# A graph attention layer with a mixture of experts: second layernorm begun beside the projection, and a sort that gives nodes before weights

### What is the reference?

```python
x = x + gnn(layernorm(x), adj, Wks, Wqs, Wvs, Wo)   # softmax(q k / 8 - 1e16 (1 - adj)) v Wo, summed over heads
x = x + ffn(layernorm(x))
# ffn: gate_weights = softmax(relu(xf @ gw1 + gb1) @ gw2 + gb2)
#      top_w, top_idx = top_k(gate_weights, 2); top_w = softmax(top_w)
#      out = sum over e of combine[:, e] * (gelu(xf @ we1[e] + be1[e]) @ we2[e] + be2[e])
```

### What was edited?

In `project` the weights are loaded ahead of x, the statistics and moments are taken of 10 tiles first and of the other 16 beside the first chunks, and GpSimd splits the weights ahead of its memsets. In `attend` the first row of maxima may start before the mask pieces are all converted; the weights of the output projection and of the gate join the pieces that GpSimd splits. In `mix` those weights are loaded ready; the moments are taken of 14 tiles inside the projection's loop, and the first four chunks are centred and split there; GpSimd stores the normalised rows that the sync engine stored; the attention's turned input lies in the space of the experts' second weights and has 8 buffers. The sort counts the picks earlier, and one map of nodes comes before one of weights. The last sums wait for both of their inputs at once.

```diff
+FIRST_TILES, OTHER_TILES = slice(0, 2 * LOADS[0][1]), slice(2 * LOADS[0][1], TILES)
...
-TURNED = 6
+TURNED = 8
...
+SMALL = AT * D + KT * P + E
+W_PIECE = -(-(E * EXPERT + SMALL) // (CHUNKS * H))
...
+EARLY = 7
+EARLY_TILES, LATE_TILES = slice(0, 2 * EARLY), slice(2 * EARLY, TILES)
...
+    def stats_of(self, v, t):
+        v.bn_stats(self.stats[:, t, :], self.src[:, t, :]).then_inc(self.s["stats"], 1)
+
+    def variance(self, v, n, tiles):
...
+
+    def reciprocal_deviation(self, v, n, tiles):
+        s, work = self.s, self.work[:, :, tiles]
+        v.wait_ge(s["std"], n + 1)
+        v.reciprocal(work[:, 1, :], self.std[:, tiles]).then_inc(s["chain"], 1)
...
+        if self.rows_stored and c >= self.buffers:
+            a.wait_ge(self.rows_stored[r], 16 * (c // self.buffers))
         a.activation(self.xh[:, r], self.xn[:, i], ACT.Copy).then_inc(self.s["xh"], 1)
...
+            sp.dma_start(wqk32, w_qk).then_inc(w_loaded, 16)
+            sp.dma_start(wv32, w_v).then_inc(w_loaded, 16)
             for (first, end), loaded in zip(LOADS, x_loaded):
                 tiles = slice(2 * first, 2 * end)
                 sp.dma_start(x_all[:, tiles, :], x.rearrange("(t p) d -> p t d", p=P)[:, tiles, :]).then_inc(loaded, 16)
-            sp.dma_start(wqk32, w_qk).then_inc(w_loaded, 16)
-            sp.dma_start(wv32, w_v).then_inc(w_loaded, 16)
...
+            g.wait_ge(w_hi, 1)
+            g.tensor_tensor(wqk[:, LO], wqk32, wqk[:, HI], ALU.subtract).then_inc(w_lo, 1)
+            g.wait_ge(w_hi, 2)
+            g.tensor_tensor(wv[:, LO], wv32, wv[:, HI], ALU.subtract).then_inc(w_lo, 1)
...
-            g.wait_ge(w_hi, 1)
-            g.tensor_tensor(wqk[:, LO], wqk32, wqk[:, HI], ALU.subtract).then_inc(w_lo, 1)
-            g.tensor_tensor(wv[:, LO], wv32, wv[:, HI], ALU.subtract).then_inc(w_lo, 1)
...
-            normal.moments_of(v, list(zip(LOADS, x_loaded)))
+            v.wait_ge(x_loaded[0], 16)
+            for t in range(TILES)[FIRST_TILES]:
+                normal.stats_of(v, t)
+            normal.variance(v, 0, FIRST_TILES)
+            normal.reciprocal_deviation(v, 0, FIRST_TILES)
+            v.sem_inc(norm["xl"], 2)
             v.sem_inc(qk_free, 2)
...
+                if c == 2:
+                    normal.reciprocal_deviation(v, 1, OTHER_TILES)
                 for pair in range(PAIRS):
+                    if c < 2:
+                        v.wait_ge(x_loaded[c + 1], 16)
+                        for t in range(2 * LOADS[c + 1][0], 2 * LOADS[c + 1][1])[pair::PAIRS]:
+                            normal.stats_of(v, t)
+                        if (c, pair) == (1, PAIRS - 1):
+                            normal.variance(v, 1, OTHER_TILES)
...
-            for pair in range(1, PAIRS):
-                load_q(0, 0, pair)
             for i in range(H // 2):
 
                 sp.wait_ge(piece_done, 2 * (i + 1))
                 sp.dma_start(spare[:, 2 * i * PIECE:2 * (i + 1) * PIECE].rearrange("p (k n) -> p k n", k=2),
                              adj_t[2 * i:2 * i + 2].rearrange("k p n -> p k n")).then_inc(turned_in[i], 16)
+            sp.wait_ge(q_in, 32)
+            for pair in range(1, PAIRS):
+                load_q(0, 0, pair)
...
+            a.sem_inc(row_done, 2)
...
-            a.sem_inc(row_done, 2)
...
+            pe.wait_ge(piece_done, 2 * H)
...
-        smallw = sb("smallw", [P, 2, AT * D + KT * P + E], F16)
+        smallw = sb("smallw", [P, 2, SMALL], F16)
...
-        attT_in = xT_or_facts[:, 0:TURNED * 2 * AT * C].rearrange("p (s a n) -> p s a n", s=TURNED, n=C)
+        attT_in = w2[:, :, :, :, :].rearrange("p a e k n -> p (a e k n)")[:, 0:TURNED * 2 * AT * C].rearrange(
+            "p (s a n) -> p s a n", s=TURNED, n=C)
...
+            normal.begin(sp)
...
+            for c in range(CHUNKS):
+                normal.turn(sp, c, c % 2)
...
+            for c in range(CHUNKS):
+                g.wait_ge(norm["xl"], c + 3)
+                g.dma_start(xn_dram[bass.ds(c * C, C)].rearrange("(u p) n -> p u n", p=P),
+                            rows[:, c % ROWS].rearrange("p u a d -> p u (a d)")).then_inc(rows_stored[c % ROWS], 16)
...
-            v.wait_ge(small_hi, 1)
-            v.tensor_tensor(smallw[:, LO, :], small32[:, :], smallw[:, HI, :], ALU.subtract).then_inc(small_lo, 1)
-
...
-            normal.moments_of(v, [])
+                    if t == EARLY_TILES.stop - 1:
+                        normal.variance(v, 0, EARLY_TILES)
+                        normal.reciprocal_deviation(v, 0, EARLY_TILES)
+                        v.sem_inc(norm["xl"], 2)
+                    c, part = divmod(t - EARLY_TILES.stop, 2)
+                    if 0 <= c < ROWS:
+                        (normal.centre, normal.low)[part](v, c, c % 2)
+            normal.variance(v, 1, LATE_TILES)
+            normal.reciprocal_deviation(v, 1, LATE_TILES)
...
-            over_ahead(v, (lambda c, i: normal.centre(v, c, i), lambda c, i: normal.low(v, c, i)), relu_low, ROWS)
+            over_ahead(v, (lambda c, i: normal.centre(v, c, i), lambda c, i: normal.low(v, c, i)), relu_low, ROWS, ROWS)
...
+            v.wait_ge(tables_in, 16)
+            link(v.tensor_scalar(pick16[:, :, :], rank[:, :, :], TOP - 0.5, None, ALU.is_lt))
+            v.sem_inc(pick_done, 1)
...
-                link(v.tensor_tensor(product[:, :, :], picked[:, :, :], comb[:, :, :], ALU.mult))
-                link(v.tensor_reduce(weight[:, at], product[:, :, :], AX, ALU.add))
-            link(v.tensor_scalar(weight_hl[:, HI], weight[:, :], 1.0, None, ALU.mult))
-            link(v.tensor_tensor(weight_hl[:, LO], weight[:, :], weight_hl[:, HI], ALU.subtract))
...
-            for part in (HI, LO):
-                link(v.tensor_tensor(facts[:, :, 2 + part], is_block[:, :, :],
-                                     weight_hl[:, part].unsqueeze(2).to_broadcast([P, USES, BLOCKS]), ALU.mult))
             v.sem_inc(sorted_done, 1)
...
+            facts_ps = map_ps[0].rearrange("p (a b) -> p a b", a=2)
...
+            for k in range(TOP):
+                at = slice(k * TILES, (k + 1) * TILES)
+                link(v.tensor_scalar(picked[:, :, :], rank[:, :, :], float(k), None, ALU.is_equal))
+                link(v.tensor_tensor(product[:, :, :], picked[:, :, :], comb[:, :, :], ALU.mult))
+                link(v.tensor_reduce(weight[:, at], product[:, :, :], AX, ALU.add))
+            link(v.tensor_scalar(weight_hl[:, HI], weight[:, :], 1.0, None, ALU.mult))
+            link(v.tensor_tensor(weight_hl[:, LO], weight[:, :], weight_hl[:, HI], ALU.subtract))
+            for part in (HI, LO):
+                link(v.tensor_tensor(facts[:, :, 2 + part], is_block[:, :, :],
+                                     weight_hl[:, part].unsqueeze(2).to_broadcast([P, USES, BLOCKS]), ALU.mult))
+            v.sem_inc(sorted_done, 1)
...
+            low_half(0, 0)
+            v.wait_ge(mapped, 2)
+            weights_ps = map_ps[1].rearrange("p (a b) -> p a b", a=2)
+            link(v.tensor_scalar(node[:, 2], weights_ps[:, HI], 1.0, None, ALU.mult))
+            link(v.tensor_tensor(block_weight[:, :], node[:, 2], weights_ps[:, LO], ALU.add))
             v.sem_inc(biased_done, 2)
-            low_half(0, 0)
             over_blocks(v, blocks)
...
-            a.dma_start(small32[:, 0:AT * D].rearrange("p (k n) -> p k n", k=AT), w_o).then_inc(small_in, 16)
-            a.dma_start(small32[:, AT * D:AT * D + KT * P].rearrange("p (k n) -> p k n", k=KT), gw1).then_inc(small_in, 16)
-            a.dma_start(small32[:, AT * D + KT * P:], gw2).then_inc(small_in, 16)
+            a.dma_start(smallw[:, :, :], w_dram[:, :, E * EXPERT:E * EXPERT + SMALL]).then_inc(small_in, 16)
...
-            a.wait_ge(small_in, 48)
-            a.activation(smallw[:, HI, :], small32[:, :], ACT.Copy).then_inc(small_hi, 1)
...
+            normal.deviation(a, 0, EARLY_TILES)
+            for c in range(ROWS):
+                normal.high(a, c, c % 2)
+            normal.deviation(a, 1, LATE_TILES)
...
             a.wait_ge(experts_done, 1)
+            a.wait_ge(sorted_done, 2)
...
-            pe.wait_ge(small_lo, 1)
+            pe.wait_ge(small_in, 16)
...
+            pe.wait_ge(x1_done, TILES)
...
-            pe.wait_ge(sorted_done, 1)
-            for j in range(TOP * TILES):
-                last = pe.matmul(map_ps, is_row[:, j, :], facts[:, j].rearrange("p a b -> p (a b)"), start=(j == 0),
-                                 stop=(j == TOP * TILES - 1))
-            last.then_inc(mapped, 1)
+            def map_facts(half):
+                pe.wait_ge(sorted_done, half + 1)
+                for j in range(TOP * TILES):
+                    last = pe.matmul(map_ps[half], is_row[:, j, :],
+                                     facts[:, j, 2 * half:2 * half + 2].rearrange("p a b -> p (a b)"), start=(j == 0),
+                                     stop=(j == TOP * TILES - 1))
+                last.then_inc(mapped, 1)
+
+            map_facts(0)
...
+            map_facts(1)
...
```

(114 more changed lines are left out.)

### Where does the old version spend its time?

One profiled execution on the slowest core, in us unless ns is written; L12 is line 12 of the kernel. 1 busy time (PEld: TensorE's weight loads), 2 busy tenths in 40 slices (PEclk: granted clock), 3 DMA queues, 4 the chain that ended last, 5 costly groups with the idle time before them and its releaser, 6 DMA issues. The chain is left out here.

```text
span 2326.2 us, 60003 instructions
## 1 busy us (share of the span) xinstructions
PE 2089.8 (90%) x23629; PEld 1712.3 (74%) x23630; DVE 1898.4 (82%) x4418; ACT 1738.0 (75%) x2519; POOL 866.8 (37%) x981
## 2 busy tenths in 40 slices
PE   3959999999999999999999999999999996417993
PEld 2636888888888888888788888888888875316882
DVE  4638999999999999999999999999999973573444
ACT  3447989889898989898898989989898880403551
POOL 3002343434343434344443434443434340006771
PEclk9978999999999999999999999999999997558997
DMA  5772333333333333434343333333333219625666
GB/s 147 181 212 69 98 98 98 95 102 99 97 94 103 91 105 90 108 86 110 86 112 85 106 91 108 88 102 95 103 94 86 47 33 215 166 96 124 150 149 214
DMA packets 269121, 257.90 MB, mean 111 GB/s; under 512 B 162625, under 2 KB 229953, under 8 KB 268097
## 3 DMA queue, kind: packets, MB, share of 16 engines
q1 hardware_dynamic: 253552, 219.35, 36.5%
q0 software_dynamic: 6528, 17.83, 2.6%
q10 hardware_dynamic: 8784, 17.17, 2.0%
HBM read 142.71 MB, written 37.90 MB: 78 GB/s over the span
## 5 line engine op out<-in xcount | busy, mean ns | idle before, releaser
L675 ACT ACTIVATE prob<-scores 128x768 f32<-128x768 f32 (+1 forms) x832 | 727.0, 874 | 39.6 <-PE scores L748 23.9
L746 PE MATMUL scores<-Q,K 128*128 128x256 f16 x2704 | 737.6, 273 | 0.2 <-ACT prob_hl L677 0.2
L747 PE MATMUL scores<-Q,K 128*128 128x256 f16 x2704 | 737.6, 273 | 0.0
L677 ACT ACTIVATE prob_hl<-scores 128x768 f16<-128x768 f32 (+1 forms) x832 | 730.6, 878 | 0.0
L527 POOL TENSOR_TENSOR prob_hl<-prob,prob_hl 128x768 f16<-128x768 f32 x208 | 344.1, 1654 | 1031.9 <-ACT prob_hl L677 1031.9
L589 DVE TENSOR_TENSOR prob_hl<-prob,prob_hl 128x768 f16<-128x768 f32 (+1 forms) x624 | 673.3, 1079 | 58.3 <-ACT prob_hl L677 56.6
L762 PE MATMUL outp<-V,prob_hl 128*128 128x129 f16 x5408 | 585.4, 221 | 2.9 <-DVE prob_hl L589 2.1
L764 PE MATMUL outp<-V,prob_hl 128*128 128x65 f16 x5408 | 563.7, 193 | 0.0
L576 DVE CUSTOM_DVE_ANT_0 ring<-ring,mask 128x512 f32<-128x512 f32 (+1 forms) x784 | 497.9, 670 | 51.7 <-PE ring L725 42.6
L725 PE MATMUL ring<-K,Q 128*128 128x512 f16 (+1 forms) x1456 | 482.7, 370 | 37.8 <-ACTq L692 24.4
L762 PEld LDWEIGHTS outp<-V,prob_hl 128*128 128x128 f16 x5408 | 490.2, 97 | 25.9 <-DVE prob_hl L589 3.4
(11 more groups left out here) (170 smaller groups left out, 2031.2 us busy)
## 6 DMA issues: line engine op xcount, KB each, us to landing
K<-K SPq DMA_DIRECT2D x104, 416.0 KB, 4.0
stage<-in_adj SPq DMA_DIRECT2D x97, 416.0 KB, 3.2
stage<-in_adj_t SPq DMA_DIRECT2D x97, 416.0 KB, 4.2
w<-in_w_all SPq DMA_DIRECT2D x105, 79.0 KB, 2.8
w_dram<-w SPq DMA_DIRECT2D x104, 79.0 KB, 2.5
w<-w_dram ACTq DMA_DIRECT2D x4, 2048.0 KB, 14.0
q_dram<-qk SPq DMA_DIRECT2D x52, 128.0 KB, 2.5
K<-qk SPq DMA_DIRECT2D x52, 128.0 KB, 2.5
```

The costliest lines, as they stand in the source:

```text
L675: a.activation(prob[:, g % 2, 0:cols], scores[:, g % 2, 0:cols], ACT.Exp)
L677: a.activation(prob_hl[:, g % 2, HI, 0:cols], scores[:, g % 2, 0:cols], ACT.Exp).then_inc(probs_done, 1)
L746: pe.matmul(o, K[:, h, t * P:(t + 1) * P], Q[:, parity, h, :], start=True, stop=False)
L747: pe.matmul(o, K2[:, u, t * P:(t + 1) * P], Q2[:, u, :], start=False, stop=False)
```

### What were the times without the change?

| | before |
|---|---|
| median of 3 runs | 2328.52 us (2327.7 to 2329.0) |
| the profiled execution | 2328.55 us |
| its span | 2326.2 us |
| PE busy | 2089.8 us (90%) |
| DVE busy | 1898.4 us (82%) |
| ACT busy | 1738.0 us (75%) |
| POOL busy | 866.8 us (37%) |

### What was predicted before the run?

Four stretches outside the long attention loop change, each timed by a chain of waits on one core. Savings of 11 + 11 + 5 + 1 + 15 - 2 = 41 us gave 2287 us, range 2273 to 2302.

### Did it help?

New time over old: 0.9857, so faster.

The changed kernel took 2295.2 us (median of 4 runs, 2293.8 to 2297.4) where the kernel before, run again, took 2328.1 (median of 4 runs, 2325.4 to 2329.0); the ratio is 0.9857, with a 95% interval of 0.9845 to 0.9869. Its profiled execution took 2295.0 us, with a span of 2293.2 us, 33.0 us under the span before.

The account below looks back on a forecast made before the run.

Parts of the forecast that it names:

- the start: Before TensorE's first projection, which waits 35.0 us: weights landing ahead of x and ten tiles' statistics first save 11 us.
- The statistics of the other 16 tiles: In the first projection: VectorE does them while TensorE, which bounds the projection, is busy; no cost was put down.
- The first maxima: Before the attention's first exponential: maxima run during the mask's conversion, so nearly all of ScalarE's 11.9 us wait goes; 11 us.
- The sort: On the path to the nodes: weights' products, small operations and the counts' wait leave, the map's wait shrinks; about 15 us.
- the wait for the counts: In the sort: this wait of 2.9 us leaves the path to the nodes.
- the wait for the map: In the sort: this wait of 8.5 us loses about 2.5 us, as the map has half its columns.
- second map: Ahead of the experts' second product: an added map gives 2 us back.
- The second layernorm: Output projection to gate: the gate's 9.9 us wait goes, VectorE's added work stretches the projection by 5; net 5 us.
- the smaller weights: At the output projection: weights loaded ready in half precision give 1 or 2 us more; 1 entered the sum.
- The slower end: In the 104 attention steps: GpSimd's 8% longer weight pieces delay TensorE, 0.5 us a step, ending at 2340 us; slower 0.02.

### Why was the prediction right in sign, and 8 us too low?

The changed kernel took 2295.2 us where 2328.1 was measured before. The forecast was 2287, a gain of 41 us; 33 came. The end lies only 8 us off because the other stretches brought about 5 us more than their terms, which hides part of a larger miss at the start.

**The step that failed is the start.** The forecast gave 11 us for loading the weights ahead of x and for taking the moments of ten tiles first, and put nothing else between the loads and the first product. But the change also put two GpSimd memsets of 5.6 us behind the splitting of the weights, exactly where VectorE now forms the moments. In the changed kernel's trace two operations of VectorE on ten elements per partition took 5.37 and 5.61 us, each to the end of the memset in flight, against 0.18 us before. TensorE started at 34.4 us instead of 35.0. With the memsets cut into 13 pieces of about 0.5 us, issued behind the chunks' low halves, the two operations took 0.17 us each, TensorE started at 24.1 us, and the kernel took 2284.9 us: the collision cost 10.3 us, nearly all that the start was to bring.

The trace also shows which pairs collide. The two held operations multiply one input by a constant (`tensor_scalar`). A sum and a difference with both inputs in SBUF took 0.16 us each beside the memset, which only writes; a like sum beside GpSimd's second subtraction for the weights, which reads, took 1.64 us and ended with it; and the statistics, with one input, ran beside the first of these subtractions at 0.34 us a tile, against 0.33 in the kernel before. A product with two inputs, issued 0.08 us behind the first held operation, ended with it too; the trace doesn't tell whether it was held itself or stood in line. The Trainium skill, page "SBUF — State Buffer", section "Who interferes with whom", has this rule: VectorE and GpSimd share a pair of ports as an exclusive lock, taken by VectorE in its two-port modes, among them those of `tensor_scalar`, and for a second SBUF input against a GpSimd operation that reads; the loser "fully blocks". The trace agrees where it can tell, at 5.37 us for an operation of 0.17.

The start missed a second, smaller term. The statistics of the other 16 tiles were taken as free beside TensorE. From TensorE's start to its first value product the first chunk took 8.0 us in place of 6.9, and the next two took 18.5 in place of 16.7: 2.9 us in all, and 2.5 with the memsets cut up (7.6 and 18.5). VectorE frees the PSUM buffers there, and a late VectorE holds TensorE: in the projection TensorE waited 6.9 us for VectorE in place of 5.0. No run moved these statistics back, so this term rests on the traces alone. It accounts for the attention's beginning 2.4 us later though TensorE had begun 0.6 us sooner.

**The first maxima were right.** The forecast gave 11 us for starting the first maxima during the conversion of the mask. The stretch from the attention's start to the first exponential lost 12.0, and with the maxima held back the kernel took 2307.0 us, 11.8 more.

**The sort was right, but its second map was not free.** The forecast gave 15 us for taking the weights' work off the path to the nodes, with a shorter map and earlier counts. The stretch lost 14.7. With the weights' work put back ahead of the nodes the kernel took 2307.1 us, 11.9 more, and the stretch 10.8, so the order is the main part. Of the smaller terms the wait for the counts lost 1.0 us, not 2.9, and the wait for the map 3.4, not 2.5. The 2 us put down for a second map don't show in the sum: from the last node operation to the first weighing of an expert's result, 25.4 us became 25.1. Yet the map did hold TensorE. The experts' second product started 2.7 us behind the low half that it needs, where it had started 0.1 us behind it. Two things that the forecast didn't have made up for that: the first gathered block came to TensorE 8.0 us after the last node operation in place of 10.0, and the second product took 2.81 us at a granted clock of 1.00 (2.4 GHz) in place of 4.47 us. In the kernel before it came behind 2.9 us of waiting, and the granted clock around it (2112 to 2117 us) was 0.66, between the two levels of 1.2 and 2.4 GHz. So the map's cost was about as forecast, and that it vanished from the sum was luck.

**The second layernorm was right, with two terms off.** The forecast gave a net 5 us for taking the moments of 14 tiles inside the projection: 9.9 us of the gate's wait, less 5 by which VectorE's extra work would stretch the projection. The projection from its fifth tile to its last took 30.3 us in place of 28.5, so the stretch is near 2 and not 5, and the part behind the projection lost 8.6. With the moments taken after the projection again the kernel took 2304.5 us, 9.3 more, with runs spread over 5 us; its trace shows 5.5 us more from the projection's first sum to the logits. The 1 us for the smaller weights did not come where it was expected: with them ready at once, the projection's first sum still came 16.6 us after the attention's last reciprocal (16.5 before), since the attention's turned result then was the last to come. But in the run with the late moments the projection's sums took 40.8 us, against 43.1 in the kernel before. Whether the ready weights, the 8 buffers for the turned input or something else gave these 2.3 us, no run tells.

The main cause of the 33 us is thus three serial chains shortened: 14.7 us in the sort, 12.0 at the first maxima and 7.8 from the projection's first sum to the logits, less 2.4 lost before the attention. The slower end that the forecast named, with the attention held up by GpSimd's longer weight pieces, is not seen: 1732.3 us before and 1732.5 after.

### What carries over to other kernels?

Before work is moved on one of VectorE and GpSimd, list what the other one does at that moment: a GpSimd memset of 5.6 us stopped a VectorE operation of 0.17 for 5.4, and the second one stopped the next link of the chain. Cut such fills into short pieces, and put them beside work that has slack. In a serial chain, ask of each operation whether the next engine needs its result now; what it doesn't need goes behind the hand-over, where 10.7 us of VectorE work was mostly hidden here by the gather's latency. There, too, look at GpSimd first: with that work moved behind the hand-over two of the gather's issues on GpSimd took 3.4 and 3.6 us, against 0.96 for most, and TensorE waited 1.3 us for the second block's rows. With the work put back ahead none of the first 12 issues took over 1.03 us, and TensorE ran both blocks without that wait.

### What did the runs show of the hardware?

VectorE's ten-element operations (0.17 us) waited out memsets 30 times their own length (5.6 us). Between two memsets issued back to back VectorE got through only what was already waiting; the next link of the chain met the next memset, 0.05 us behind its start. A memset of one partition over 6656 elements took 5.64 us, as long as one of 128 partitions (5.63), so the row of ones cost as much as the whole of the zeros. The normalised rows stored through GpSimd's queue landed 4.3 us after issue (median of 13), through the sync engine's 2.4 us in the kernel before; the turned loads of these rows rose from 2.7 to 5.0 us as well, so the queue need not be the reason. With four buffers no wait for a store shows in either trace.
